# Where the squares of the gated output and the gate products stand in PSUM: one bank for the first squares, two for the first gate products

## The chip, the cores and the metric

The kernel runs on one core of a Trainium2 chip. The metric is the device time of one execution in microseconds (us), the median of several. PE is the matrix engine (TensorE), DVE is VectorE, ACT is ScalarE, POOL is GpSimd, SP issues transfers. PSUM, where PE writes, has eight banks of 128 x 512 numbers of 32 bits; they are called bank 0 to bank 7 here. DVE and ACT can read and write them too.

## The reference

Four layers are added to a residual of 1024 tokens (2 sequences of 512) by 512 features, each after a layer norm: a Mamba-2 mixer, a mixture of experts, a block-masked linear layer, the mixture of experts again. The change lies in the mixer, cut here to what matters:

```
zxbcdt = hidden @ in_proj_w.T                  # gate, x, B, C, dt
xBC = silu(causal_conv4(xBC) + conv_b)
y = Y_diag + Y_off + D * x                     # state-space scan in chunks
y = y * silu(gate)
yg = y.reshape(b, l, 8, 1024)                  # 8 groups
var = mean(yg * yg, axis=-1)
y = (yg * rsqrt(var + EPS)) * norm_w
return y @ out_proj_w.T
```

## The kernel before

**Passes and steps.** The mixer is a loop of eight passes, one for each group of 1024 channels. A pass has 44 large products of PE, called steps k = 0 to 43, each of 12 matmuls of 128x512 (three for each of four contraction slices, since a product is split into high and low parts). Steps 0 to 19 (NCONV = 20) make the inputs of the convolution, ten tiles of channels by two sequences. Steps 20 to 35 (NGATE = 16) make the gate, eight tiles by two sequences; n = k - 20 counts them. Steps 36 to 43 (TT = 8) are the output projection, with twice as many matmuls. After the loop come the other layers, about 450 us.

**Order.** Each engine runs its own program in a fixed order that is written out by hand: a Python loop over k emits for every engine what it does in step k, with shifts. The engines meet at counting semaphores: `now` waits for a count within the pass, `before` for one of the pass before. An instruction that waits holds back all that stand behind it on its engine.

**What the engines do for a step.** For a convolution step ACT does the first tap (L891), DVE the other three (L1203, 3 instructions), ACT a tanh, written back into the step's bank (L899), and DVE, one step later, reads the bank for the last time (L1212, semaphore `conv_ok`). For a gate step ACT takes the tanh of the bank (L923), DVE combines it with the bank (L1247, `gate_ok`), POOL multiplies the result into Y (L711, `y_gated`) one step later. Two steps after the gate's ACT squares the gated Y (L941, `sq_ok`), and three steps after it DVE adds the square to one of two accumulators (L1243, `ss_add`). The first two squares are written to the accumulators themselves, the other 14 to PSUM. In step 37 PE sums the accumulators (L1646, `ss_mm`) and ACT takes the root (L952, `nrm_sd`).

**Small products.** Within steps 4 to 26 PE also does small products for 16 units u of the scan, after the large one of the step: the state product (L1582, step u + 10, bank 6 = ST), a transpose of the convolved x (L1610, step u + 8, banks 3 and 5 = TR), the diagonal block (L1625, step u + 11, bank 4 = DG) and the off-diagonal block (L1639, step u + 11, bank 7 = OF). DVE reads them with L1171 (`xs_ok`), L1186 and L1191 (`s_ok`), L1228 (`ydiag_ok`) and L1234 (`off_ok`). The diagonal product needs two products of decay by POOL (L687), and ACT's L911 and L871 ahead of these; POOL's L661 adds the off-diagonal block, L673 scales x, L694 makes the low part of a weight. In steps 28 to 35 ACT makes the high part of an output weight (L846) and DVE the low part (L1152), first thing in the step. DVE's order in step 30 is: L1152, the add of square 7, the gate of step 30.

**Banks.** `big_bank(k)` gives the bank of a large product. Steps 0, 1 and 2 use banks 6, 7 and 4, and all later ones go round banks 1, 2, 0. So PE waits, before step k, for the last read of step k - 3. `sq(n)` puts the squares 2 to 15 alternately into the two transpose banks 3 and 5; squares 2 and 3 wait for the last reads of the transposes, later ones for the add of the square two before.

Of the kernel before, what the change touches and what calls it, by code (L numbers as in the profile page):

```python
# [9 lines left out]
BATCH = 2  # L10
# [8 lines left out]
TT = TOK // P  # L19
# [14 lines left out]
def hybrid_layer(nc, x_d, wconv_d, wgate_d, wout_d, wdt_d, cpar_d, gpar_d, dtb_d, alog_d,  # L34
# [8 lines left out]
    with ctx:  # L43
# [96 lines left out]
        bank = [ctx.enter_context(nc.psum_tensor(f"bank{n}", [P, HID], f32)) for n in range(8)]  # L140
        TR, DG, ST, OF = (3, 5), 4, 6, 7

        def sq(n):
            return bank[TR[n % 2]][:, :]

        def b4(n):
            return bank[n][:, :].rearrange("p (a b) -> p a b", a=4)
# [11 lines left out]
        def table(k, m=None):  # L159

            if m is None:
                return hp_all[:, :, :, k, :].rearrange("p g t h -> p (g t) h")
            return hp_all[:, :, m * CH:(m + 1) * CH, k, :].rearrange("p g t h -> p t g h")

        def heads_bank(n):
            return bank[n][:, :].rearrange("p (t g h) -> p t g h", t=CH, g=GROUPS)
# [26 lines left out]
        NCONV, NGATE = CONV * BATCH, 2 * TT  # L193
        NBIG = NCONV + NGATE + TT
        UNITS = XT * BATCH
# [3 lines left out]
        def counted(name, n):  # L199
            s = sem(name)  # L200
            per[name] = (s, n)
            return name
# [9 lines left out]
        conv_ok = counted("conv_ok", NCONV)  # L212
# [8 lines left out]
        xs_ok = counted("xs_ok", UNITS)  # L221
# [5 lines left out]
        off_ok = counted("off_ok", UNITS)  # L227
        diag_mm = counted("diag_mm", UNITS)
        ydiag_ok = counted("ydiag_ok", UNITS)
# [5 lines left out]
        ss_add = counted("ss_add", NGATE - BATCH)  # L235
# [55 lines left out]
        def inc(instr, name, n=1):  # L291
            instr.then_inc(per[name][0], n)

        def now(eng, name, i, n):

            eng.wait_ge(per[name][0], per[name][1] * (i + 1) + n)

        def before(eng, name, i, n):

            eng.wait_ge(per[name][0], per[name][1] * i + n)  # L300
# [42 lines left out]
            else:  # L343
                wait(eng, wo_lo, i, p - (PIECES - XT) + 1)

        EARLY = [ST, OF, DG]
        BANKS = EARLY + [(k - 2) % 3 for k in range(len(EARLY), NBIG)]

        def big_bank(k):
            return BANKS[k]  # L350

        def big_bank_free(eng, i, k):

            if k < 3:
                before(eng, (s_ok, off_ok, ydiag_ok)[k], i, UNITS)
                return
            same = [q for q in range(NBIG) if BANKS[q] == BANKS[k]]
            q, wait = (max(q for q in same if q < k), now) if min(same) < k else (max(same), before)
            if q < NCONV:
                wait(eng, conv_ok, i, q + 1)  # L360
            elif q < NCONV + NGATE:
                wait(eng, gate_ok, i, q - NCONV + 1)
            else:
                wait(eng, res_ok, i, q - NCONV - NGATE + 1)
# [31 lines left out]
        def unit(u):  # L396

            return u // 2, u % 2
# [19 lines left out]
        def gate_unit(k):  # L418
            return GATES[k - NCONV]
# [348 lines left out]
        def _(act):  # L768
# [4 lines left out]
            def step(instr):  # L773
                steps[0] += 1
                instr.then_inc(act_step, 1)
                return steps[0]
# [29 lines left out]
            for b in range(BATCH):  # L806
                act.wait_ge(pe_step, b + 1)
                n = step(nc.scalar.activation(v_hm[:, b * SEQ:(b + 1) * SEQ], bank[b][:, :], ACT.Identity,
                                              bias=dtb[:, 0:1]))
            act.wait_ge(act_step, n)  # L810
            n = step(nc.scalar.activation(u_hm, v_hm, ACT.Abs))
            act.wait_ge(act_step, n)
            n = step(nc.scalar.activation(u_hm, u_hm, ACT.Exp, scale=-1.0))
# [7 lines left out]
            n = step(nc.scalar.activation(v_hm, c_hm, ACT.Exp))  # L821
# [3 lines left out]
            n = step(nc.scalar.activation(table(2), table(2), ACT.Exp))  # L825
            assert n == PREP["decay"], n
            for m in range(2):
                n = step(nc.scalar.activation(table(3, m), heads_bank(6 + m), ACT.Exp))
# [9 lines left out]
            with act.Fori(0, GROUPS) as i:  # L838
# [10 lines left out]
                for k in range(NBIG + 4):  # L849
# [53 lines left out]
                    if 0 <= u < UNITS:  # L903
                        pair, b = unit(u)
                        for h in range(2):
                            n = 2 * u + h
# [9 lines left out]
                    if NCONV <= k < NCONV + NGATE:  # L916
                        n = k - NCONV
# [12 lines left out]
                    if NCONV <= ks < NCONV + NGATE:  # L930
                        tile, b = gate_unit(ks)
                        n = ks - NCONV
                        now(act, y_gated, i, n + 1)
                        if n == 0:
                            before(act, ss_mm, i, 1)
                        if n >= 2 * BATCH:
                            now(act, ss_add, i, n - 2 * BATCH + 1)
                        elif n >= BATCH:
                            now(act, xs_ok, i, UNITS - 2 + n - BATCH + 1)
                        dst = sq(n) if n >= BATCH else acc[:, b, :]  # L940
                        inc(nc.scalar.activation(dst, Y[:, tile, b * SEQ:(b + 1) * SEQ], ACT.Square), sq_ok)  # L941
                    for t, m in y_evac(k):
# [95 lines left out]
        def _(dve):  # L1038
# [109 lines left out]
            with dve.Fori(0, GROUPS) as i:  # L1148
# [6 lines left out]
                for k in range(NBIG + 4):  # L1155
# [82 lines left out]
                    if BATCH <= n < NGATE:  # L1238
                        b = GATES[n][1]
                        now(dve, sq_ok, i, n + 1)  # L1240
                        if n > BATCH:
                            now(dve, ss_add, i, n - BATCH)
                        inc(TTn(acc[:, b, :], acc[:, b, :], sq(n), ALU.add), ss_add)  # L1243
# [239 lines left out]
        def _(pe):  # L1483
# [49 lines left out]
            with pe.Fori(0, GROUPS) as i:  # L1533
                for k in range(NBIG):
                    out = bank[big_bank(k)][:, :]
                    if k < NCONV:
                        tile, b = conv_unit(k)
                        s = W_SLOT[tile]
                        if b == 0:
                            piece_split(pe, i, tile)  # L1540
                        big_bank_free(pe, i, k)
                        for kt in range(KT):
                            last = three(out, xh[:, kt, b * SEQ:(b + 1) * SEQ], xl[:, kt, b * SEQ:(b + 1) * SEQ],
# [3 lines left out]
                    elif k < NCONV + NGATE:  # L1547
                        tile, b = gate_unit(k)
                        half, col = tile // 4, tile % 4 * P
                        if tile % 4 == 0 and b == 0:  # L1550
                            piece_split(pe, i, CONV + KT * half + KT - 1)
                        big_bank_free(pe, i, k)
                        for kt in range(KT):
                            s = W_SLOT[CONV + KT * half + kt]
                            last = three(out, xh[:, kt, b * SEQ:(b + 1) * SEQ], xl[:, kt, b * SEQ:(b + 1) * SEQ],
                                         wh[:, s, col:col + P], wl[:, s, col:col + P], kt == 0, kt == KT - 1, False)
                        inc(last, big_mm)
                    else:
                        t = k - NCONV - NGATE
                        big_bank_free(pe, i, k)  # L1560
                        for m in range(2):
                            now(pe, y_lo, i, 2 * t + m + 1)
                            for j in range(4):
                                if t == 0:
                                    piece_split(pe, i, PIECES - XT + 4 * m + j)
                                s = W_SLOT[PIECES - XT + 4 * m + j]
                                last = three(out, ah[:, m, j, :], al[:, m, j, :], wh[:, s, :], wl[:, s, :],
                                             m == 0 and j == 0, m == 1 and j == 3, True)
                            inc(last, big_mm if m else out_half)
# [3 lines left out]
                    if 0 <= u < UNITS:  # L1573
                        pair, b = unit(u)
                        now(pe, xd_ok, i, u + 1)
                        if u:
                            now(pe, s_ok, i, u)
                        else:
                            now(pe, conv_ok, i, len(EARLY))
                            now(pe, tr_act, i, 2)  # L1580
                        for c in range(CH - 1):
                            last = mm(b4(ST)[:, c, :], Bt[:, b * CH + c, :], xd[:, u % 2, c, :],  # L1582
                                      start=True, stop=True)
                        inc(last, st_mm)

                    if k - T_B in (0, 1):
# [3 lines left out]
                        for c in range(CH):  # L1590
                            t = b * CH + c
# [3 lines left out]
                    if k - T_G in (0, 1):  # L1595
# [3 lines left out]
                        for c in range(CH):  # L1599
                            t = b * CH + c  # L1600
# [29 lines left out]
                    if 0 <= u < UNITS:  # L1630
# [6 lines left out]
                        for c in range(CH - 1):  # L1637
                            t = b * CH + c + 1
# [241 lines left out]
```

## Time and profile before

| | |
|---|---|
| median of 3 runs | 2119.42 us (2113.84 to 2119.42) |
| profiled execution | 2119.42 us, its span 2117.7 us |
| PE busy | 1992.6 us (94%) |
| DVE busy | 1422.7 us (67%) |
| ACT busy | 1171.8 us (55%) |
| POOL busy | 1066.8 us (50%) |
| passes of the mixer | step 0 of the third at 467.5, of the fourth at 667.5 |

The span is the time from the first to the last instruction. "Busy" is the time in which an engine executes instructions. A timeline row gives start, length, engine, line of the kernel, operation, output and input, how many like instructions it merges, and in brackets the idle time just before it and what ended that. Matmuls are pipelined: the next one starts before the row of the one before it ends.

### The profile page before, as it was taken

To read this page: it belongs to the slowest core of one execution; us is meant where nothing else is said; L and a number is where in the kernel's file an instruction comes from. 1 tells how busy PE (TensorE), PEld (TensorE's weight loads), DVE (VectorE), ACT (ScalarE), POOL (GpSimd) and SP (SyncE) were. 2 spreads that over 40 slices of the span, in tenths; PEclk is the share of its full clock that TensorE was granted. 3 is DMA by queue.
4 is the path that set the end of the run, shared out by engine and by line. 5 is a ranking of instruction groups with operands and counts; after the bars stand their busy time and mean duration, and the time that the engine had idled before them with its cause. 6 is when DMAs were issued, how large, how long until landed. Compare 5 with 4: busy or idle time off the path is not lost.

```text
span 2117.7 us, 39183 instructions
## 1 busy us (share of the span) xinstructions
PE 1992.6 (94%) x11776; PEld 1648.5 (78%) x11776; DVE 1422.7 (67%) x2710; ACT 1171.8 (55%) x2553; POOL 1066.8 (50%) x955
## 2 busy tenths in 40 slices
PE   3899999999999999999999999999999889988998
PEld 2687888788877888788888788878888677765776
DVE  6697589749875976697579748974986551286214
ACT  2596369537853874496469537853884225321441
POOL 1298149705951793189239814970694125320423
PEclk8899999999999999999999999999999899999999
DMA  2453035114512341343135203521450349813894
GB/s 76 141 149 91 27 113 165 59 43 125 159 52 68 113 137 41 87 133 101 36 99 160 78 27 121 168 62 38 121 154 24 106 151 394 319 50 115 289 396 160
DMA packets 143908, 261.75 MB, mean 124 GB/s; under 512 B 19536, under 2 KB 35920, under 8 KB 143696
## 3 DMA queue, kind: packets, MB, share of 16 engines
q1 hardware_dynamic: 134848, 231.35, 34.5%
q0 software_dynamic: 7520, 24.65, 3.6%
q10 hardware_dynamic: 1328, 3.15, 0.4%
q8 instruction: 106, 1.74, 0.3%
q14 instruction: 106, 0.87, 0.1%
HBM read 233.38 MB, written 25.69 MB: 122 GB/s over the span
## 4 chain that ended last, share of the span: by engine, by line
issue 28%; DVE 27%; PE 27%; POOL 15%; ACT 2%; DVEq 1%; POOLq 0%; DMA 0%; ACTq 0%; SPq 0%
PE bank L1492 16%; DVE Y L1203 7%; POOL Y L711 7%; PE bank L1775 5%; DVE Y L1212 3%; PE bank L1787 3%; DVE mem L1191 3%; DVE mem L1171 2%; POOL wl L694 2%; DVE E L1234 2%; DVE quad L1203 2%; DVE Y L1228 2%; POOL Y L661 2%; POOL mem L687 1%; POOL cv L687 1%
## 5 line engine op out<-in xcount | busy, mean ns | idle before, releaser
L1492 PE MATMUL bank<-xh,wh 128*128 128x512 f32 x1288 | 524.0, 407 | 22.1 <-POOL wl L694 13.2
L1492 PE MATMUL bank<-xh,wl 128*128 128x512 f32 x1288 | 505.1, 392 | 0.0
L1492 PE MATMUL bank<-xl,wh 128*128 128x512 f32 x1288 | 503.2, 391 | 0.0
L694 POOL TENSOR_TENSOR wl<-raw,wh 128x512 fp32r<-128x512 f32 x144 | 184.1, 1284 | 493.3 <-ACT wh L846 493.3
L1203 DVE SCALAR_TENSOR_TENSOR Y<-bank,cpar,Y 128x511 f32<-128x511 f32 (+2 forms) x384 | 287.1, 748 | 28.7 <-ACT Y L891 19.7
L1492 PEld LDWEIGHTS bank<-xh,wh 128*128 128x128 f32 x1288 | 243.4, 189 | 74.5 <-issue 18.3
L1492 PEld LDWEIGHTS bank<-xh,wl 128*128 128x128 f32 x1288 | 242.6, 188 | 53.7
L1492 PEld LDWEIGHTS bank<-xl,wh 128*128 128x128 f32 x1288 | 243.7, 189 | 45.6 <-issue 0.5
L1492 PE MATMUL bank<-wh,ah 128*128 128x512 f32 x576 | 230.7, 400 | 17.9 <-DVE al L1419 17.2
L1492 PE MATMUL bank<-wl,ah 128*128 128x512 f32 x576 | 228.1, 396 | 0.0
L1492 PE MATMUL bank<-wh,al 128*128 128x512 f32 x576 | 227.7, 395 | 0.0
L711 POOL TENSOR_TENSOR Y<-Y,gt 128x512 f32<-128x512 f32 x128 | 178.7, 1396 | 87.3 <-DVE gt L1247 86.5
L1255 DVE TENSOR_TENSOR al<-Y,ah 128x512 fp32r<-128x512 f32 x128 | 95.7, 747 | 188.1 <-ACT ah L949 188.1
L949 ACT ACTIVATE ah<-Y 128x512 fp32r<-128x512 f32 x128 | 80.6, 630 | 211.9 <-PE bank L1492 211.9
L923 ACT ACTIVATE gt<-bank 128x512 f32<-128x512 f32 x128 | 76.4, 597 | 185.9 <-POOL Y L711 125.2
L687 POOL TENSOR_TENSOR mem<-mem,quad 128x512 f32<-128x512 f32 x128 | 162.9, 1297 | 0.0
L726 POOL DMA_INDIRECT cv<-xn_dram,toks x62 | 63.2, 1019 | 193.7 <-DVE toks L1399 107.5
L911 ACT ACTIVATE mem<-mem,hpt 128x128 f32<-128x128 f32 x512 | 156.3, 393 | 0.0
L891 ACT ACTIVATE Y<-bank,cpar 128x512 f32<-128x512 f32 x128 | 99.4, 776 | 102.5 <-PE bank L1492 102.3
L661 POOL TENSOR_TENSOR Y<-Y,E 128x384 f32<-128x384 f32 x128 | 129.5, 1012 | 40.3 <-DVE E L1234 40.3
L1492 PEld LDWEIGHTS bank<-wh,ah 128*128 128x128 f32 x576 | 110.6, 192 | 44.8 <-DVE al L1419 18.3
L673 POOL TENSOR_TENSOR mem<-mem,hpt 128x384 f32<-128x384 f32 x128 | 107.1, 837 | 63.2 <-DVE mem L1171 63.2
(214 smaller groups left out, 3888.6 us busy)
## 6 DMA issues: line engine op xcount, KB each, us to landing
mem<-c_rows SPq DMA_DIRECT2D x128, 256.0 KB, 3.8
mem<-wffn_d SPq DMA_DIRECT2D x62, 512.0 KB, 8.1
E<-e_rows SPq DMA_DIRECT2D x256, 96.0 KB, 3.5
raw<-wconv_d SPq DMA_DIRECT2D x80, 256.0 KB, 2.8
cv<-c_rows SPq DMA_DIRECT2D x64, 256.0 KB, 4.3
spare<-c_rows SPq DMA_DIRECT2D x64, 256.0 KB, 4.4
raw<-wgate_d SPq DMA_DIRECT2D x64, 256.0 KB, 2.7
raw<-wout_d SPq DMA_DIRECT2D x64, 256.0 KB, 2.7
```

The lines of the kernel that those rows point to most:

```text
L661: inc(pool.tensor_tensor(dst, dst, E[:, u % ER, :], ALU.add), y_ok)
L673: inc(pool.tensor_tensor(xd[:, u % 2, :, :].rearrange("p c (h d) -> p c h d", d=HD), xs[:, u % 3, 0:CH - 1, :].rearrange("p c (h d) -> p c ...
L687: inc(pool.tensor_tensor(L[n % LR], L[n % LR], G[:, b * CH:(b + 1) * CH, :].rearrange("p c i -> p (c i)"), ALU.mult), lg_ok)
L694: inc(pool.tensor_tensor(wl[:, W_SLOT[p], :], raw[:, R_SLOT[p], :], wh[:, W_SLOT[p], :], ALU.subtract), w_lo)
L711: inc(pool.tensor_tensor(dst, dst, gt[:, n % 2, :], ALU.mult), y_gated)
L891: inc(nc.scalar.activation(dst, bank[big_bank(k)][:, :], ACT.Identity, scale=cpar[:, tile, TAPS - 1:TAPS], bias=cpar[:, tile, TAPS:TAPS + ...
L911: last = nc.scalar.activation(L[n % LR][:, c * P:(c + 1) * P], L[n % LR][:, c * P:(c + 1) * P], ACT.Relu, scale=-1.0, bias=hp[:, b * CH + ...
L949: inc(nc.scalar.activation(ah[:, m, :, :], rows_of(t, m), ACT.Copy), y_hi)
L1203: last = STT(dst[:, s:SEQ], bank[big_bank(k)][:, 0:SEQ - s], cpar[:, tile, TAPS - 1 - s:TAPS - s], dst[:, s:SEQ], ALU.mult, ALU.add)
L1255: inc(TTn(al[:, m, :, :], rows_of(t, m), ah[:, m, :, :], ALU.subtract), y_lo)
L1492: got = mm(out, l, r, start=first and n == 0, stop=last and n == 2)
L1775: last = mm(bank[2 + tau % 2][:, a * P:(a + 1) * P], tgu[tau % GU_RING][:, a, kt * P:(kt + 1) * P], xT[tau % 2][:, kt, :], start=kt == 0, ...
```

## The change

Banks of the gate products: steps 20 to 27 (n < 8) alternate between banks 1 and 2; steps 28 to 35 go round 1, 2, 0, and the output steps round 0, 1, 2. Squares 2 to 7 all go to bank 0, squares 8 to 15 alternately to banks 4 (DG) and 7 (OF). The waits follow: square 2 waits for the last convolution read of bank 0, squares 3 to 7 each for the add of the square before, squares 8 and 9 for the last reads of banks 4 and 7, later ones for the add of the square two before. PE's step 30, the first gate product in bank 0, waits for the add of square 7. Steps 0 to 2 wait for the adds of the pass before as well. By the same rule as before, step 20 (bank 1) now waits for the convolution of step 18, step 21 (bank 2) for that of step 19, and steps 22 to 29 for the gate of two steps before.

```
         def sq(n):
-            return bank[TR[n % 2]][:, :]
+            return bank[SQ_BANK if n < SQ_LATE else (DG, OF)[n % 2]][:, :]
...
-        EARLY = [ST, OF, DG]
-        BANKS = EARLY + [(k - 2) % 3 for k in range(len(EARLY), NBIG)]
+        SQ_BANK, SQ_LATE = 0, 8
+        BANKS = [ST, OF, DG] + [(k - 2) % 3 for k in range(3, NCONV)] \
+            + [1 + n % 2 if n < SQ_LATE else (n - SQ_LATE + 1) % 3 for n in range(NGATE)] + [t % 3 for t in range(TT)]
...
             if k < 3:
                 before(eng, (s_ok, off_ok, ydiag_ok)[k], i, UNITS)
+                before(eng, ss_add, i, NGATE - BATCH)
+                return
+            if k == NCONV + SQ_LATE + 2:
+                now(eng, ss_add, i, SQ_LATE - BATCH)
                 return
...
-                        if n >= 2 * BATCH:
-                            now(act, ss_add, i, n - 2 * BATCH + 1)
-                        elif n >= BATCH:
-                            now(act, xs_ok, i, UNITS - 2 + n - BATCH + 1)
+                        if n == BATCH:
+                            now(act, conv_ok, i, NCONV - 2)
+                        elif BATCH < n < SQ_LATE:
+                            now(act, ss_add, i, n - BATCH)
+                        elif n >= SQ_LATE + 2:
+                            now(act, ss_add, i, n - 2 - BATCH + 1)
+                        elif n == SQ_LATE:
+                            now(act, ydiag_ok, i, UNITS)
+                        elif n == SQ_LATE + 1:
+                            now(act, off_ok, i, UNITS)
                         dst = sq(n) if n >= BATCH else acc[:, b, :]
...
-                            now(pe, conv_ok, i, len(EARLY))
+                            now(pe, conv_ok, i, 3)
```

## Rows read from the trace of the kernel before

**Rows 1.** Busy time by engine in one stretch, granted PE clock, DMA share.

```profile
core 0: us, PE busy (x) PEld busy (x) DVE busy (x) ACT busy (x) POOL busy (x), PEclk, DMA share, GB/s
80.00:1667.00 1587.00, 1555.92 (x9353) 1300.39 (x9352) 1180.62 (x2172) 1002.24 (x2236) 919.16 (x796) 1.00 0.32 94
```

**Rows 2.** PE's waits from 80 to 1667: total, times, longest.

```profile
PE bank L1625 <- POOL cv L687: 10.5, 8, 1.3
PE bank L1625 <- POOL mem L687: 8.4, 8, 1.1
```

**Rows 3.** ACT's idle time ahead of the squares, L941, whole run: us, times.

```profile
  POOL Y L711: 9.3, 8
```

**Rows 4.** PE in order of time, third pass, step 20 to step 21.

```profile
555.52 0.47 PE L1492 MATMUL bank<-xh,wh 128*128 128x512 f32 x1
...
558.37 0.83 PE L1582 MATMUL bank<-mem,quad 128*128 128x128 f32 x6
559.04 0.60 PE L1610 MATMUL bank<-ident,Y 128*128 128x128 f32 x4
...
560.59 0.94 PE L1639 MATMUL bank<-quad,mem 128*128 128x128 f32 x6
561.28 0.47 PE L1492 MATMUL bank<-xh,wh 128*128 128x512 f32 x1
```

**Rows 5.** DVE in order of time, last reads of convolution steps 18 and 19.

```profile
558.09 0.68 DVE L1212 SCALAR_TENSOR_TENSOR Y<-bank,Y 128x512 f32<-128x512 f32 x1
...
561.62 0.68 DVE L1212 SCALAR_TENSOR_TENSOR Y<-bank,Y 128x512 f32<-128x512 f32 x1
```

**Rows 6.** POOL in order of time, its step 21.

```profile
565.53 0.99 POOL L661 TENSOR_TENSOR Y<-Y,E 128x384 f32<-128x384 f32 x1
```

**Rows 7.** PE in order of time, small products of steps 24 and 25.

```profile
581.41 0.83 PE L1582 MATMUL bank<-mem,quad 128*128 128x128 f32 x6
583.30 1.09 PE L1625 MATMUL bank<-mem 128*64 128x128 f32 x16 [1.06 <-POOL mem L687]
...
587.85 0.83 PE L1582 MATMUL bank<-mem,quad 128*128 128x128 f32 x6
589.99 1.09 PE L1625 MATMUL bank<-cv,mem 128*64 128x128 f32 x16 [1.32 <-POOL cv L687]
```

**Rows 8.** DVE in order of time, steps 26 to 30.

```profile
597.85 0.68 DVE L1247 SCALAR_TENSOR_TENSOR gt<-gt,bank 128x512 f32<-128x512 f32 x1
...
602.69 0.67 DVE L1243 TENSOR_TENSOR cv<-cv,bank 128x512 f32<-128x512 f32 x1
...
604.00 1.87 DVE L1152 SCALAR_TENSOR_TENSOR wl<-raw,gpar,wh 128x512 fp32r<-128x512 f32 x1
605.79 0.68 DVE L1243 TENSOR_TENSOR cv<-cv,bank 128x512 f32<-128x512 f32 x1
...
606.99 0.74 DVE L1152 SCALAR_TENSOR_TENSOR wl<-raw,gpar,wh 128x512 fp32r<-128x512 f32 x1
```

**Rows 9.** PE in order of time, first matmuls of steps 28 and 30.

```profile
599.24 0.39 PE L1492 MATMUL bank<-xh,wh 128*128 128x512 f32 x1
...
604.68 0.39 PE L1492 MATMUL bank<-xh,wh 128*128 128x512 f32 x1
```

**Rows 10.** ACT in order of time, square 7 and the weight of step 30.

```profile
605.46 0.59 ACT L941 ACTIVATE bank<-Y 128x512 f32<-128x512 f32 x1
605.98 0.72 ACT L846 ACTIVATE wh<-raw,gpar 128x512 fp32r<-128x512 f32 x1
```

**Rows 11.** POOL in order of time, the gate of step 28.

```profile
604.04 1.28 POOL L711 TENSOR_TENSOR Y<-Y,gt 128x512 f32<-128x512 f32 x1 [1.82 <-DVE gt L1247]
```

**Rows 12.** PE in order of time in the later layers, two starts after idle time.

```profile
1723.76 1.04 PE L1751 MATMUL bank<-quad 128*128 128x32 bf16 x32 [4.93 <-DVE quad L1393]
...
1872.15 0.79 PE L1492 MATMUL bank<-wh,ah 128*128 128x512 f32 x1 [8.35 <-DVE al L1419]
```

**Rows 13.** Stretches around these two starts, columns as in rows 1.

```profile
1721.30:1731.40 10.10, 5.97 (x44) 4.81 (x45) 5.10 (x9) 0.63 (x1) 3.26 (x3) 0.50 0.31 96
1868.10:1878.10 10.00, 5.95 (x14) 4.69 (x15) 9.13 (x20) 2.21 (x3) 0.00 (x0) 0.50 0.00 0
```

## The prediction

> **What bounds the kernel now.** I read the page, then the granted clock of the eight passes, then the waits of the matrix engine (PE) over the eight passes, then one pass (the third, 467 to 667 us) engine by engine in order of time. PE is busy for 1556 of the 1587 us from 80 to 1667, nearly all of the eight passes, at full clock [rows 1]. Over all eight passes PE's longest repeated waits are two, both for the GpSimd (POOL) multiply of L687, counted eight times each, so once per pass: 10.5 + 8.4 = 18.9 us in all, 2.4 us per pass [rows 2]. So nearly every microsecond for which PE is made to wait is lost, except as far as it takes the place of these 2.4 us. The reader is to see in the rows when each result that PE will newly wait for is finished now, against when PE starts without it.
>
> **What the change removes.** ScalarE (ACT) no longer waits for xs_ok before squares 2 and 3. The only thing the trace has ACT idle for ahead of the squares is POOL's gate product, 9.3 us in eight passes [rows 3], which the change keeps. Transpose banks 3 and 5 come free, but nothing is made to use them sooner: the next pass's first transposes still wait for nrm_sd. I cost this at nothing, cover or no cover.
>
> **Edits that only look like waits.** PE's extra wait in steps 0 to 2 is for adds that its own ss_mm of the pass before has already waited for: nothing. Step 3's bank now waits for the last residual instead of the one before it, with three whole products of other banks (3 x 2.72) in between: nothing. Squares 8 and 9 wait for reads of banks 4 and 7 made at step 26: nothing.
>
> **Step 20, bank 1 instead of bank 0.** Now PE starts the step-20 product at 555.52 and frees itself for step 21 at 561.28, 5.76 later [rows 4]. It will have to wait for the last read of bank 1 by the convolution of step 18, the L1212 at 558.09, 0.68 long [rows 5], so to 558.77, plus 0.08 to hand over: start 558.85, a stall of 3.33 us. Queued behind it on PE are that step's state, transpose, diagonal and off products, which VectorE (DVE) needs. The L1212 of step 19 is what step 21 (bank 2) waits for. It ends now at 561.62 + 0.68 = 562.30 [rows 5]; if it slips by all of PE's 3.33 it ends at 565.63. PE reaches step 21 at 558.85 + 5.76 = 564.61, so the second stall is between nothing and 1.0 us. DVE's five small instructions from the state product (+2.85, 561.70) to L1212 take some 2.1 us where they don't queue, so about 564.5: I take nothing. Downstream POOL is nearly full: its L661 at 565.53 [rows 6] needs DVE's E, whose product starts on PE at +5.07 [rows 4] = 563.92, is read 1.08 later and takes 0.56, so 565.56; with a DVE queue a little later POOL falls behind by 0.35, no more. So POOL's results of the two waits [rows 7] come 0.35 later while PE comes 3.33 later, and both waits vanish. From the state product to the diagonal one PE takes 1.89 in step 24 and 2.14 in step 25 [rows 7]; without a wait it is the length of the state product, 0.67 (558.37 to 559.04) [rows 4]. So 1.22 + 1.47 = 2.69 of the 3.33 is given back, and **0.64 us per pass** stays. If POOL were held back as much as PE, all 3.33 would stay. I take 0.64, since POOL's own queue, not PE, sets its times here.
>
> **Steps 21 to 29, two banks instead of three.** PE will wait for the gate of two steps before. The tightest is step 28: the gate of step 26 ends at 597.85 + 0.68 = 598.53 [rows 8], PE starts at 599.24 [rows 9], 0.7 us later; both move alike. Nothing, with 0.7 us of cover.
>
> **Step 30, bank 0 after seven squares.** PE starts now at 604.68 [rows 9]. It will have to wait for DVE's add of square 7, which in DVE's queue comes after the gate of step 29 and after the out-weight L1152 of step 30. And the squares now share one bank, so each waits for the add of the one before. In the times of the pass as it is now: add 5 ends 602.69 + 0.67 = 603.36 [rows 8], so square 6 starts at 603.42 and ACT's L846 behind it 0.52 later, ending 604.65. DVE's L1152 of step 29 starts 604.68 instead of 604.00, but ends as before at 604.00 + 1.87 = 605.87, since it is held until 0.55 after POOL's product (604.04 + 1.28) [rows 8, 11]; the next L1152, at 606.99, took 0.74 without that. Add 6 starts as before at 605.79 and ends at 606.47, and the gate of step 29 behind it keeps its time too. Square 7 starts at 606.53, not 605.46 [rows 10]; L846 0.52 later runs 607.05 to 607.77; L1152 of step 30 meets POOL's product of gate 29 (about 607.14 to 608.42), so ends at 608.97; add 7 ends at 609.57 and PE starts at 609.64. **Stall 4.96 us per pass.** If L1152 were never held, the same chain ends at 608.76: 4.1 us. I take 4.96, as 1.87 against 0.74 [rows 8] shows the hold. The Trainium skill (SBUF — State Buffer, Who interferes with whom) says that a DVE instruction with two SBUF inputs and a GpSimd one that reads SBUF exclude each other for their whole length; by it the stall is the 4.96, without it the 4.1. No PE wait follows this stall in the pass, so nothing gives it back.
>
> **The clock.** In the trace PE sat idle 4.93 us and 8.35 us between dense products in the later layers [rows 12], and each time the granted clock was 0.50, that is 1.2 GHz, over a stretch that began in the idle time and lasted on after work resumed: to 1731.4 (7.7 us after 1723.76) and to 1878.1 (6.0 us after 1872.15) [rows 13]. In the eight passes no idle time is over 1.4 us, and the clock is full [rows 1, 2]. An idle of 4.96 is as long as the shorter of the two: I take it that the clock falls, and that the 6.0 us of dense work after it lose half: **3.0 us per pass**. Bounds: nothing, and 3.8 (half of 7.7). For the 3.3 us of step 20 the trace shows no idle of that kind: nothing if the clock holds, 3.0 if it falls (and POOL is then held back with it, so nothing is given back); I take half of them, 1.5. The Trainium skill (TensorE: Matmul & The Clock Gate, HAM oscillation) says that idle gaps between bursts of matmuls put the array back to half clock, each time anew. By it both stalls would pay.
>
> **Sum.** 0.64 + 4.96 + 3.0 + 1.5 = 10.1 per pass, x 8 = 81 us. On the profiled execution's own time, 2119.42 (span 2117.7 and 1.7 around it; it is also the median of the three runs): **2200 us**, +3.8%.
>
> **Rivals.**
> A. The two stalls as worked out, and the clock stays full: 8 x (0.64 + 4.96) = 45, 2164 us. For it: no single rule in the rows says 4.96 must drop it. Against it: 4.93 did.
> B. Hidden: the waits are met before PE gets there, time unchanged, 2119. It would need L1212 of step 18 and add 7 to be 3.3 and 5 us earlier than the rows put them in order; nothing moves them up.
> C. Faster, by pacing: the hold at step 20 lets POOL catch up so that both POOL waits (2.4 per pass) vanish, and the new stalls cost less than that. It wins only when the two together stay under 2.4 us per pass; at best 18.9 us, 2100. Against it: step 30 alone is above 4.
> D. Two banks become the bound: if the gate of step 26 comes over 0.7 us later than now relative to PE, or the clock falls at both stalls always, or step 20's 3.33 isn't given back. The last two together: 3.33 + 4.96 + 2 x 3.0 = 14.3, x 8 = 114, 2234; the clock alone at both: 11.6 x 8 = 93, 2212.
>
> **How the numbers follow.** The forecast case (stalls, the clock falls at step 30, at step 20 in none to all passes: 8 x 8.6 = 69 to 93, so 2188 to 2212) gets 0.70; A 0.15; D beyond the clock alone 0.07; B 0.05; C 0.03. The range must take in A with its lower bound (8 x 4.7 = 38, 2157) and the forecast case with its loose ends: 2158 to 2218 holds 0.85. A measurement of this kernel can tell about 0.3% (6 us) from no change: faster 0.03, same 0.05, slower 0.92.
>
> **What would show it.** In the profile of the changed kernel: PE waits for DVE's L1212 (some 3.3 us, eight times) and for L1243's counterpart, the add (some 5 us, eight times); the two waits for L687 gone; squares 3 to 7 waiting for DVE; granted clock under full in slices of the passes, and the pass 209 to 211 us long instead of 200. The forecast is wrong if PE's wait at step 30 is for something earlier in DVE's queue, if POOL slips with PE at step 20, or if the clock holds through 5 us of idleness.

## The result and the profile after

The changed kernel takes 2188.01 us (median of 4 runs, 2186.38 to 2189.52) against 2117.77 us before (4 runs). The ratio is 1.0334, 95% interval 1.0316 to 1.0353: 70 us slower. The forecast was 2200 us, range 2158 to 2218.

In the changed kernel the lines behind the first edit have shifted: the large products are L1503 (L1492 before), the last convolution read L1223 (L1212), DVE's add L1254 (L1243), the gate L1258 (L1247), DVE's output weight L1163 (L1152), the square L952 (L941), ACT's weight L851 (L846), POOL's gate product L716 (L711), the state and diagonal products L1593 and L1636 (L1582 and L1625).

First the waits of PE over the eight passes (total, times, longest), which answer to [rows 2].

```profile
PE bank L1503 <- DVE cv L1254: 38.1, 8, 4.8
PE bank L1503 <- DVE Y L1223: 25.7, 16, 3.1
PE bank L1503 <- POOL wl L699: 6.1, 7, 1.0
```

Once per pass PE waits 4.8 us for an add of squares. Once per pass it waits 3.0 us for the last convolution read; the other eight of the 16 waits in that row are those of 0.2 us at most that were there before (1.5 us in all). The two waits for the decay product of POOL are gone.

Step 20 of the third pass on PE in order of time, which answers to [rows 4], and then DVE's last reads of steps 18 and 19 [rows 5].

```profile
573.08 0.94 PE L1650 MATMUL bank<-quad,mem 128*128 128x128 f32 x6
577.06 0.50 PE L1503 MATMUL bank<-xh,wh 128*128 128x512 f32 x1 [3.05 <-DVE Y L1223]
...
579.92 0.83 PE L1593 MATMUL bank<-mem,quad 128*128 128x128 f32 x6
...
582.83 0.47 PE L1503 MATMUL bank<-xh,wh 128*128 128x512 f32 x1
```

```profile
576.33 0.68 DVE L1223 SCALAR_TENSOR_TENSOR Y<-bank,Y 128x512 f32<-128x512 f32 x1
...
580.79 0.29 DVE L1197 COPY mem<-bank 128x128 f32<-128x128 f32 x1 [2.06 <-PE bank L1593]
581.11 0.98 DVE L1202 SCALAR_TENSOR_TENSOR mem<-mem,hpt,bank 128x64 f32<-128x64 f32 x4
582.01 0.68 DVE L1223 SCALAR_TENSOR_TENSOR Y<-bank,Y 128x512 f32<-128x512 f32 x1
```

The read ends at 577.01 and PE starts at 577.06. DVE's read of step 19 ends at 582.69 and PE starts step 21 at 582.83, 5.77 us after step 20, the same distance as before [rows 4]: no second stall, with 0.14 us to spare. In step 25 the diagonal product follows the state product by 0.76 us, not 2.14 [rows 7]:

```profile
602.96 0.83 PE L1593 MATMUL bank<-mem,quad 128*128 128x128 f32 x6
603.72 1.09 PE L1636 MATMUL bank<-mem 128*64 128x128 f32 x16
```

Step 30. First DVE in order of time, steps 28 to 30, which answers to [rows 8], then ACT [rows 10], then PE [rows 9].

```profile
620.28 1.48 DVE L1163 SCALAR_TENSOR_TENSOR wl<-raw,gpar,wh 128x512 fp32r<-128x512 f32 x1 [0.44 <-ACT wh L851]
621.68 0.67 DVE L1254 TENSOR_TENSOR cv<-cv,bank 128x512 f32<-128x512 f32 x1
622.28 0.68 DVE L1258 SCALAR_TENSOR_TENSOR gt<-gt,bank 128x512 f32<-128x512 f32 x1
623.67 1.19 DVE L1163 SCALAR_TENSOR_TENSOR wl<-raw,gpar,wh 128x512 fp32r<-128x512 f32 x1 [0.71 <-ACT wh L851]
624.78 0.68 DVE L1254 TENSOR_TENSOR cv<-cv,bank 128x512 f32<-128x512 f32 x1
625.38 0.67 DVE L1258 SCALAR_TENSOR_TENSOR gt<-gt,bank 128x512 f32<-128x512 f32 x1
626.77 1.18 DVE L1163 SCALAR_TENSOR_TENSOR wl<-raw,gpar,wh 128x512 fp32r<-128x512 f32 x1 [0.71 <-ACT wh L851]
627.87 0.68 DVE L1254 TENSOR_TENSOR cv<-cv,bank 128x512 f32<-128x512 f32 x1
```

```profile
622.39 0.60 ACT L952 ACTIVATE bank<-Y 128x512 f32<-128x512 f32 x1 [0.55 <-DVE cv L1254]
...
625.49 0.60 ACT L952 ACTIVATE bank<-Y 128x512 f32<-128x512 f32 x1 [0.94 <-DVE cv L1254]
626.03 0.71 ACT L851 ACTIVATE wh<-raw,gpar 128x512 fp32r<-128x512 f32 x1
```

```profile
623.45 0.39 PE L1503 MATMUL bank<-xh,wl 128*128 128x512 f32 x1
628.60 0.79 PE L1503 MATMUL bank<-xh,wh 128*128 128x512 f32 x1 [4.76 <-DVE cv L1254]
...
633.61 0.39 PE L1503 MATMUL bank<-xh,wh 128*128 128x512 f32 x1
```

And POOL's gate product beside DVE's output weight of step 30; below it the product of the same step in the kernel before, beside the weight at 606.99 [rows 8]:

```profile
626.13 1.27 POOL L716 TENSOR_TENSOR Y<-Y,gt 128x512 f32<-128x512 f32 x1 [1.82 <-DVE gt L1258]
```

```profile
607.14 1.74 POOL L711 TENSOR_TENSOR Y<-Y,gt 128x512 f32<-128x512 f32 x1 [1.83 <-DVE gt L1247]
```

Read step 30 backwards: PE starts at 628.60 when add 7 has ended (628.55). The add stood behind L1163, which waited for ACT's weight, which stood behind square 7, which waited for add 6 (ended 625.46). The first matmuls of step 30 start 0.43 us apart, those after 633.4 start 0.23 us apart. The granted clock of two stretches, the passes and a part of step 30, columns as in [rows 1]:

```profile
80.00:1735.00 1655.00, 1579.86 (x9353) 1315.10 (x9351) 1176.69 (x2172) 1007.28 (x2236) 916.64 (x796) 0.98 0.31 90
628.60:632.50 3.90, 3.90 (x9) 3.13 (x10) 0.00 (x0) 0.00 (x0) 0.00 (x0) 0.50 0.25 67
```

The clock is at 1.2 GHz in step 30 after the stall, in each of the eight passes, and at 0.98 in the mean of the passes instead of 1.00.

**Where the time went.** First matmul to first matmul in the third pass, after against before: from step 0 to step 27 it is 0.72 us longer; from step 29 to step 30 it is 7.64 instead of 2.72, so 4.92 longer; from step 30 to step 31 5.01 instead of 2.72, so 2.29 longer; from there to the next pass 0.3 longer. That is 8.2 us, x 8 = 66. In two passes, the first and the last, the clock also falls in step 20, which takes 7.37 instead of 5.77: 3 us more. That is 69 us for the eight passes. What lies ahead of them and behind them was 4 us shorter in the profiled execution, which leaves the 65 us between the two profiled executions. The medians differ by 70: the profiled execution before took 2119.42, the top of its range, and the one after 2184.44, less than the four behind its median.

### The profile page after: what moved, and what is told of

It is laid out like the page before. It is cut to its first block, busy times and chain, and to the rows that moved or that the text cites. A ratio compares the mean times of both kernels' runs of the same rounds, so it can differ in the third digit from the quotient of the medians.

```text
span 2182.7 us, 39215 instructions
## 1 busy us (share of the span) xinstructions
PE 2009.5 (92%) x11776; PEld 1659.4 (76%) x11776; DVE 1419.1 (65%) x2710; ACT 1176.9 (54%) x2553; POOL 1065.8 (49%) x955
## 3 DMA queue, kind: packets, MB, share of 16 engines
q8 instruction: 106, 1.74, 0.3%
## 4 chain that ended last, share of the span: by engine, by line
issue 31%; DVE 28%; PE 24%; POOL 14%; ACT 1%; DMA 1%; DVEq 1%; POOLq 0%; SPq 0%; ACTq 0%
PE bank L1503 14%; DVE Y L1214 7%; POOL Y L716 6%; PE bank L1786 5%; DVE Y L1223 3%; DVE mem L1202 3%; PE bank L1798 3%; DVE mem L1182 2%; DVE E L1245 2%; POOL Y L666 2%; DVE quad L1214 2%; POOL spare L692 2%; DVE Y L1239 2%; POOL mem L692 2%; POOL wl L699 1%
## 5 line engine op out<-in xcount | busy, mean ns | idle before, releaser
L1503 PE MATMUL bank<-xh,wh 128*128 128x512 f32 x1288 | 534.2, 415 | 85.2 <-DVE cv L1254 38.1
L1503 PE MATMUL bank<-xh,wl 128*128 128x512 f32 x1288 | 512.4, 398 | 0.0
L1503 PE MATMUL bank<-xl,wh 128*128 128x512 f32 x1288 | 511.4, 397 | 0.0
L1503 PEld LDWEIGHTS bank<-xh,wh 128*128 128x128 f32 x1288 | 248.3, 193 | 144.1 <-DVE cv L1254 41.4
L1503 PEld LDWEIGHTS bank<-xh,wl 128*128 128x128 f32 x1288 | 247.5, 192 | 56.1
L1503 PEld LDWEIGHTS bank<-xl,wh 128*128 128x128 f32 x1288 | 248.8, 193 | 46.9 <-issue 0.5
L716 POOL TENSOR_TENSOR Y<-Y,gt 128x512 f32<-128x512 f32 x128 | 176.8, 1381 | 151.2 <-DVE gt L1258 150.2
L1503 PE MATMUL bank<-wh,ah 128*128 128x512 f32 x576 | 230.1, 400 | 18.6 <-DVE al L1430 17.9
L1503 PE MATMUL bank<-wl,ah 128*128 128x512 f32 x576 | 227.6, 395 | 0.0
L1503 PE MATMUL bank<-wh,al 128*128 128x512 f32 x576 | 227.6, 395 | 0.0
L1503 PEld LDWEIGHTS bank<-wh,ah 128*128 128x128 f32 x576 | 110.5, 192 | 45.6 <-DVE al L1430 19.0
```

The lines of the kernel that those rows point to most:

```text
L716: inc(pool.tensor_tensor(dst, dst, gt[:, n % 2, :], ALU.mult), y_gated)
L1503: got = mm(out, l, r, start=first and n == 0, stop=last and n == 2)
```

## The experiments

The runs that follow took turns with the kernel before on the same chip (its median there was 2116 to 2118 us).

**e1, step 20 back in bank 0.** The stall of step 20 is undone. Square 2 must then wait for the gate product of step 20 too, and the banks of the later steps change places; step 30 keeps bank 0 and its wait.

```
+            + [0] + [1 + (n + 1) % 2 if n < SQ_LATE else (2, 1, 0)[(n - SQ_LATE) % 3] for n in range(1, NGATE)] \
+            + [(0, 2, 1)[t % 3] for t in range(TT)]
...
                         if n == BATCH:
                             now(act, conv_ok, i, NCONV - 2)
+                            now(act, gate_ok, i, 1)
```

> The changed kernel, but step 20 goes to bank 0 again (free then: square 2 comes four steps later), steps 21 to 27 alternate banks 1 and 2, and step 30 keeps bank 0 with its wait for the add of square 7. My theory (two separate stalls, the one of step 20 mostly paid back by the two POOL waits): PE's 3 us wait for L1223 in step 20 goes, its two waits for the decay product of POOL come back (about 1.1 and 1.3 us per pass), the 4.8 us wait in step 30 stays and so does the fall of the clock behind it: 8 x 0.73 and the low clock of two passes saved, about 2179 us. Rival (the stall of step 20 costs its full 3.3 us): 8 x 3.3 = 26 us saved, about 2161.

Measured: 2178.64 us (2178.43 to 2179.31), ratio 1.0291 (1.0274 to 1.0308). PE's waits in this run:

```profile
PE bank L1505 <- DVE cv L1256: 38.0, 8, 4.8
PE bank L1638 <- POOL cv L693: 10.5, 8, 1.3
PE bank L1638 <- POOL mem L693: 8.2, 8, 1.0
```

9.4 us less than the changed kernel by the medians, as the first theory said. The stall of step 20 is gone, and the two POOL waits are back at their old size. This shows that they had been swallowed by it.

**e2, the gate banks alone.** The squares stay in banks 3 and 5, and step 30 doesn't wait for an add.

```
         def sq(n):
-            return bank[SQ_BANK if n < SQ_LATE else (DG, OF)[n % 2]][:, :]
+            return bank[TR[n % 2]][:, :]
...
-            if k == NCONV + SQ_LATE + 2:
-                now(eng, ss_add, i, SQ_LATE - BATCH)
-                return
```

> Half of the change: the gate products go through banks 1 and 2 and later 1, 2, 0 as in the change, but the squares stay in the transpose banks 3 and 5 with their waits of before, and step 30 waits only for the convolution's last read of bank 0. My theory: step 30's wait and the fall of the clock behind it are gone; what is left over before is 8 x 0.73 = 6 us for step 20, and up to 8 x 1.6 = 13 us if the clock falls there: 2124 to 2137. Rival (two banks for eight gate products are what costs): near the changed kernel, 2170 or more, with PE waiting for gates in steps 22 to 29.

Measured: 2139.02 us (2134.99 to 2142.33), ratio 1.0099 (1.0077 to 1.0121), so 22 over the kernel before in the same rounds (2116.62), a little above the expected 2124 to 2137. The wait of step 30 is gone and PE waits for no gate: two banks suffice in steps 22 to 29. But the clock now falls in step 20 of seven passes, where the changed kernel had it in two. The third pass, PE in order of time and the clock:

```profile
562.65 0.64 PE L1494 MATMUL bank<-xh,wh 128*128 128x512 f32 x1 [3.00 <-DVE Y L1214]
```

```profile
563.00:566.30 3.30, 3.30 (x9) 2.52 (x8) 1.32 (x3) 2.01 (x7) 2.44 (x3) 0.50 0.16 46
```

A fall in step 20 does not always cost the same. In four of the seven passes step 20 takes 1.6 us more than 5.76, in the other three, where the low clock began before PE came back, 2.6 to 2.8 more. Together that is 14.6 us.

**e9, filler in step 20.** The kernel of e2 with work for PE in the stall, which nobody reads.

```
+                        if k == NCONV:
+                            now(pe, conv_ok, i, NCONV - 2)
+                            for _ in range(12):
+                                mm(bank[0][:, :], wh[:, W_SLOT[CONV], 0:P], xh[:, 0, 0:SEQ], start=True, stop=True)
                         big_bank_free(pe, i, k)
```

> The kernel with the gate banks alone (2139 us, 21 over before, where the trace shows the granted clock low once in every pass from about step 20), with 12 more matmuls (128x512) into the idle bank 0 ahead of step 20's wait, which nobody reads: PE is busy for 2.7 of the 3.2 us. My theory (6 us of the 21 are the stall's rest, 15 are the clock that falls behind a stall of 3.2 us): the clock holds and 6 us are left, 2124. Rival (the stall of step 20 costs this by holding DVE and POOL back): 2139.

Measured: 2124.57 us (2122.31 to 2125.23), ratio 1.0038 (1.0023 to 1.0052). The start of step 20 and the clock of the passes:

```profile
556.13 3.01 PE L1557 MATMUL bank<-xh,wh 128*128 128x512 f32 x12
559.42 0.50 PE L1494 MATMUL bank<-xh,wh 128*128 128x512 f32 x1 [0.28 <-DVE Y L1214]
```

```profile
80.00:1670.00 1590.00, 1575.06 (x9431) 1315.31 (x9430) 1175.90 (x2170) 1003.79 (x2236) 920.55 (x796) 1.00 0.31 93
```

PE does 12 useless matmuls more in each pass, and the kernel is 14 us faster. PE still comes 3.3 us late to step 20, so the stall and its hold on DVE and POOL are the same; only the clock differs. So of e2's 22 us about 8 are the stall's rest and 14 the clock's.

**e5, filler in step 30.** The changed kernel with 18 such matmuls into bank 5 ahead of the wait of step 30.

```
+                        if k == NCONV + SQ_LATE + 2:
+                            for _ in range(18):
+                                mm(bank[TR[1]][:, :], wh[:, W_SLOT[CONV + KT], 0:P], xh[:, 0, 0:SEQ], start=True, stop=True)
```

> The changed kernel with 18 more matmuls (128x512) into the idle bank 5 just ahead of step 30's wait, which nobody reads: PE then is busy for some 4.1 of the 4.9 us. My theory (the stall makes the clock fall and this costs 2.3 us per pass on top): the wait shrinks to under 1 us, step 30 starts at the same time, and the granted clock stays at 2.4 GHz: 18 us saved, 2170. Rival (the slow step 30 behind the stall isn't the clock, or the clock falls for another reason): 2188, or more if the filler delays step 30.

Measured: 2174.98 us (2173.34 to 2177.2), ratio 1.0272 (1.0255 to 1.0289): 13 us saved, not 18. The wait shrank as expected:

```profile
PE bank L1503 <- DVE Y L1223: 25.7, 16, 3.0
...
PE bank L1503 <- DVE cv L1254: 5.7, 8, 0.7
```

The clock no longer falls in step 30: from step 30 to step 31 PE now takes 2.89 us, which saves 16.8 us over the eight passes. But the trace has it fall in step 20 of six passes, against two in the trace of the changed kernel, and one of the six costs 2.8 us: 7.5 us more. That makes 9.3 us, near the 8.7 between the two profiled executions.

**e4, squares 2 to 7 in two banks.** They alternate between banks 3 and 0; step 30 waits as in the change.

```
+            return bank[(TR[0], SQ_BANK)[n % 2] if n < SQ_LATE else (DG, OF)[n % 2]][:, :]
...
+                        if n == BATCH:
+                            now(act, xs_ok, i, UNITS - 1)
+                        elif n == BATCH + 1:
+                            now(act, conv_ok, i, NCONV - 2)
+                        elif n < SQ_LATE:
+                            now(act, ss_add, i, n - 2 * BATCH + 1)
```

> The changed kernel, but squares 2 to 7 alternate between banks 3 and 0, each waiting for the add of the square two before, so that the squares are no longer in single file; step 30 still waits for the add of square 7. My theory: the chain ahead of step 30 starts with square 7 at once after its tanh, and the stall is 3.7 us instead of 4.9: 8 x 1.2 = 10 us saved, 2178, if the clock still falls behind it; 2160 if it holds. Rival (the single file adds nothing, only DVE's queue counts): 2188.

Measured: 2182.32 us (2181.64 to 2184.67), ratio 1.0309 (1.0292 to 1.0326).

```profile
PE bank L1505 <- DVE cv L1256: 28.2, 8, 3.5
```

The wait is 3.5 instead of 4.8 us, as the chain says: 9.9 us less in all. Only 6 are saved. The clock still falls in step 30 of all eight passes, though for less (step 30 takes 4.45 instead of 5.01 in most: 3.4 us less in all), and in this trace it falls in step 20 of seven passes too, not two (9.0 us more).

**e6, the add ahead of the output weight in DVE's queue.**

```
-                    for p in range(PIECES - XT, PIECES - 1):
-                        if W_TICK[p] == k:
-                            out_weight_lo(p)
...
                         inc(TTn(acc[:, b, :], acc[:, b, :], sq(n), ALU.add), ss_add)
+                    for p in range(PIECES - XT, PIECES - 1):
+                        if W_TICK[p] == k:
+                            out_weight_lo(p)
```

> The changed kernel, but in DVE's queue the out-weight instruction of steps 28 to 35 stands behind the add of the square instead of ahead of it. My theory (the wait of step 30 is the queue: tanh, square 7, ACT's weight, DVE's weight, add 7): the two weight instructions leave the chain, the stall falls from 4.9 to about 2.3 us: 21 us saved, 2167, and 2149 if the clock then holds. Rival (the wait is for the square itself, whatever the order): 2188.

Measured: 2159.41 us (2156.6 to 2160.8), ratio 1.0199 (1.0182 to 1.0216).

```profile
PE bank L1503 <- DVE cv L1250: 16.7, 8, 2.1
```

28.6 us saved, of it 21.4 by the shorter wait (38.1 - 16.7). The rest is the clock, and it goes both ways: it now falls in step 30 of three passes only, which saves 12.6 us, but in step 20 of seven, which costs 9.0 more. One of the three, the second pass, where PE had waited 2.09 us and started step 30 at 411.28:

```profile
412.10:415.40 3.30, 3.30 (x9) 2.62 (x8) 0.45 (x1) 0.00 (x0) 0.00 (x0) 0.50 0.31 79
```

More than half of the wait of step 30 (2.7 of 4.8 us) is a matter of what stands ahead of the add in DVE's queue.

**e3, the squares' single file alone.** The kernel before, with squares 2 to 7 in bank 3.

```
+            return bank[TR[0] if n < 8 else TR[n % 2]][:, :]
...
+                        if n == BATCH:
+                            now(act, xs_ok, i, UNITS)
+                        elif BATCH < n <= 8:
+                            now(act, ss_add, i, n - BATCH)
+                        elif n > 8:
+                            now(act, ss_add, i, n - 2 * BATCH + 1)
```

> The kernel before with one thing of the change: squares 2 to 7 share one bank (bank 3) and each waits for the add of the square before; gate banks as before. My theory: ACT and DVE run later by about a microsecond in steps 25 to 30, PE never waits for that: 2118, within 0.3%. Rival (the serialized squares by themselves hold back gates or output weights): slower by 5 us or more.

Measured: 2115.62 us (10 runs, 2114.72 to 2117.21), ratio 0.9997 (0.9987 to 1.0006). No change: single file costs nothing as long as PE doesn't wait for its end.

**e7, four gate weights later, on the kernel before.** The two POOL waits [rows 2] are the longest that come back in every pass of the kernel before.

```
-            + [16, 16, 17, 18, 20, 21, 22, 23] \
+            + [16, 16, 17, 18, 24, 25, 26, 26] \
```

> The kernel before, with the low parts (POOL, L694) and high parts of the last four gate weights made in steps 24, 25, 26 and 26 instead of 20 to 23. If POOL's queue is what sets the two waits of PE for the decay products (2.4 us per pass), POOL now reaches them up to 5 us earlier, they vanish, and 8 x 2.4 = 19 us are saved: 2099. Rival (these waits are set by something ahead of POOL, the decays of ACT): no change, 2118. If the weights come too late for step 28, slower.

Measured: 2102.55 us (2100.43 to 2103.42), ratio 0.9933 (0.9917 to 0.995): 14 us faster than before and 85 faster than the change. PE's waits:

```profile
PE bank L1492 <- POOL wl L694: 5.4, 11, 0.8
PE bank L1492 <- DVE quad L1212: 3.8, 8, 0.5
PE bank L1492 <- DVE al L1255: 2.0, 8, 0.2
```

Both waits are gone. A new one for the low parts of the gated output (L1255), and short ones for the last weight in step 28, take part of the 19 us back.

**e10, the same weights in steps 24, 24, 25 and 25.**

> The kernel before with the last four gate weights made in steps 24, 24, 25 and 25. With 24, 25, 26 and 26 the trace has the two waits for the decay products gone, but PE comes some 0.3 us too early for the last weight in step 28. One step earlier these are there: another 8 x 0.3 = 2.4 us saved, 2100. Rival (two weights in step 24 push the decay product of step 25 back so that PE waits for it again): 2105 or more.

Measured: 2102.23 us (2101.47 to 2103.09), ratio 0.9934 (0.992 to 0.9948): as e7. Neither theory's number came out. The short waits of step 28 are gone (the row for L694 is back to 7 times), no decay product is waited for, but the wait behind has grown:

```profile
PE bank L1492 <- DVE al L1255: 4.7, 8, 0.6
```

What PE gained ahead of the gate products of steps 28 and 29 (0.5 us per pass) it gives back in step 36 (0.3) and step 26 (0.1).

**e8, the same edit as e7 on the changed kernel.**

> The changed kernel with the last four gate weights made in steps 24 to 26, the same edit as was made alone to the kernel before. My theory (the stall of step 20 has already taken the place of the two POOL waits): nothing left to save, 2188 within 0.3%. Rival (POOL's load costs PE on its own): the same 19 us saved as there, 2169.

Measured: 2198.68 us (2195.28 to 2200.54), ratio 1.0379 (1.0362 to 1.0396). Nothing is saved, which speaks against the rival, but it is 10.7 us slower than the change, which I had not expected.

```profile
PE bank L1503 <- DVE cv L1254: 46.4, 8, 5.8
```

The wait of step 30 has grown by 1.0 us per pass. Its chain starts in step 28, where POOL, now late with its gate products, holds DVE's first output weight. POOL, then DVE, in the third pass:

```profile
623.41 2.55 POOL L716 TENSOR_TENSOR Y<-Y,gt 128x512 f32<-128x512 f32 x2
```

```profile
624.29 2.22 DVE L1163 SCALAR_TENSOR_TENSOR wl<-raw,gpar,wh 128x512 fp32r<-128x512 f32 x1 [0.44 <-ACT wh L851]
```

In the changed kernel that instruction took 1.48 (620.28 above). The longer wait is 8.3 us in all. The clock falls in step 20 of five passes instead of two, which is 6 us more in this trace; together they are near the 16 us between the profiled executions.

## Why the prediction came out as it did

- **What the change removes: nothing.** Right. In the third pass none of POOL's or DVE's products for the gate starts earlier than before.
- **Step 20.** Right in place, size and cause: a wait of 3.05 us, 3.26 us from start to start, forecast 3.33. Of it 0.72 stayed, forecast 0.64, since the POOL waits vanished. e1 brought them back. The reason was that POOL would fall behind by 0.35 us only. Its decay products of step 22, before and after, show 0.33, counted from the start of the pass (467.47 and 485.74):

```profile
567.28 2.55 POOL L687 TENSOR_TENSOR spare<-spare,quad 128x512 f32<-128x512 f32 x2
```

```profile
585.89 2.51 POOL L692 TENSOR_TENSOR spare<-spare,quad 128x512 f32<-128x512 f32 x2
```

The start of step 21 was forecast as met with 0.1 us to spare; it was met with 0.14.

- **Steps 21 to 29, two banks.** Right: no wait, and e2 shows that two banks alone bring none.
- **Step 30.** Right: 4.92 us from start to start, forecast 4.96. The links of the chain stand in the rows as named: square 7 was forecast 1.07 us behind its place in the step, and it waits 0.94 for the add. e4 and e6 take out two links and the wait falls to 3.5 and 2.1 us, where the chain said 3.7 and 2.3 from start to start. The hold of the output weight by POOL is in the rows: DVE's instruction of step 30 took 1.18 us where alone it took 0.74 [rows 8], and 2.22 in e8 where two POOL products ran; each ended 0.55 us after POOL's row (626.13 + 1.27 = 627.40 against 627.95). Where DVE's instruction came first, at 606.99, it was POOL's product that took longer, 1.74 instead of 1.28. Here the Trainium skill's rule (SBUF — State Buffer, Who interferes with whom) and the trace agree.
- **The clock at step 30.** Right that it falls in each pass, too large by a quarter: the term was 3.0 us per pass, measured 2.3 (step 30 to step 31, 5.01 against 2.72). I had taken the whole of a slow stretch of 6.0 us from another layer; here the matmuls are slow for 4.8 us (628.60 to 633.4), since the slow stretch began while PE was still idle (the granted clock of 626.5 to 628.5 is 0.50 too). That makes the forecast 5.6 us too high.
- **The clock at step 20.** This is the term that was mis-sized most. I had it at 1.5 us per pass, half of 3.0. It was 1.6 in two of eight passes, so 0.4: 8.8 us too much. Both its parts were off. A fall here cost 1.6 in the changed kernel, not 3.0; in the other runs it cost 1.6 to 2.8. And it came in two passes of eight in the change's trace, six in e5, five in e8, seven in e2, e4 and e6, each time behind the same stall of 3.0 us. Why it spares some passes stays open. Whether the number belongs to the kernel is not shown either: there is one trace of each, and the mean granted clock of the changed kernel's five executions went from 0.964 to 0.968, with the profiled one at the top, so the others may have had more falls.
- **The sum.** 10.1 us per pass forecast, 8.2 measured, plus 3 us for the two falls at step 20. The clock was 14.4 us too dear in it; about 3 us stand against that, most of them the 0.3 us per pass behind step 31, which the sum did not have and which no run looks into. So the second to seventh passes took 208.1 to 208.6 us, not 209 to 211. Rival A (the clock stays full) would have been 2164; e5 and e9 show that the clock is the difference, for the step behind the stall starts as late there (7.67 us after step 29 in e5, 7.64 in the change; 9.0 us after step 19 in e9 and e2), and yet the kernel is faster as soon as PE has something to do. Rivals B and C didn't come about: no stall was hidden, and only the POOL waits were won back. Of rival D, the clock at both stalls is what e4 did, in seven passes of eight.

## What to carry to other kernels

Before one buffer less is taken for granted, look up in the trace when its last reader ends against when the busy engine comes back to it, and follow the reader's queue back: here 3.3 and 4.9 us could be read from the rows to within a tenth. A stall of the matrix engine can cost more than its length, since the clock can fall behind it; useless matmuls in the gap show how much of it is the clock. And a stall isn't fully lost where the same engine would have waited later anyway, which also means that removing such a later wait only helps the kernel that has no stall ahead of it.

## What the runs showed of the hardware that was not expected

- An idle time of 3.0 us between dense products was followed by a granted clock of 1.2 GHz in some passes and not in others of the same run; one of 2.1 us was in three passes of eight (e6); those of 3.5 us (e4) and 4.8 us were in all eight. The waits of 1.3 us and less in the passes of the kernel before never were. What a fall cost behind the same 3.0 us was 1.6 to 2.8 us, more where the low clock began before PE came back (e2). The Trainium skill (TensorE: Matmul & The Clock Gate, HAM oscillation) tells of such a return to half clock in each turn of a loop; the trace agrees for the stall of 4.8 us, and for that of 3.0 us in two passes of eight only.
- With filler in step 30 (e5) the clock no longer fell there, but step 20 had the fall in six passes instead of two. Whether the edit did this, or executions of one kernel differ so much, is not shown. Either way the savings did not simply add up: e4 saved 6 us and not 9.9, e5 13 and not 18.
- Twelve matmuls per pass that nobody reads made a kernel 14 us faster (e9 against e2).
